# Explicit instruction orders for the prologue, the seam and the drain of a fused attention and FFN block

### What is the reference?

```python
q, k, v = (heads(Wq), heads(Wk), heads(Wv))            # heads(w): x @ w.T, 2 heads of 64
k = k / max(norm(k), 1e-12)
gamma, lam = sigmoid(Wg * k + bg), sigmoid(Wl * k + bl)
rho = (1.0 - lam) * gamma
def step(S, inp):
    S = rho_col * S + (1.0 - rho_col) * outer(v_t, k_t)
    y_t = einsum('bhv,bhvk->bhk', q_t, S)
x = layernorm(x + ys @ Wo.T)
# FFN, hidden width 352, every operand through fp4_quant_dequant (blocks of 16)
h = silu(fp4_linear(x, w_gate)) * fp4_linear(x, w_up)
x = layernorm(x + fp4_linear(h, w_down))
```

### What does the change do?

Every engine's parts become named functions (`k_proj`, `scan`, `max_x`, ...). The prologue (groups 0 to 3), the seam (group 6 to pair 6) and the drain (pairs 13 to 15) become written-out lists of calls, different on each engine; groups 4 to 7 use a new `step`, unrolled; the FFN in between keeps its `step2`, in a loop.

- Loads: x of groups 0 and 1 and two weight loads are issued from ScalarE's queue; the first projection no longer waits for the gate columns and the constants; eight warming matmuls (bf16, zeros) come ahead of it.
- FFN weights: divided by their scale on VectorE (before on GpSimd) and rounded by the method that x uses, with a square on ScalarE and two passes on VectorE; GpSimd does only the last product.
- Attention step: VectorE begins with the statistics; the small operations on `cum` come after the copy of v and the norm of k, and the scan of a group ends the step; the sums and output projection come a step later in TensorE's queue.
- PSUM in the FFN: both up products in banks 4 to 7, turned x and h and the down product in banks 2 and 3; the first two pairs turn x in banks 4 and 6.
- Drain: rounding and quantising of h of the last pair run on VectorE; judging whether the gates reach too far comes behind the last norm of h.

```diff
-        ps_up = [ps[:, 4:6, 0:FF], ps[:, 2:4, 0:FF]]
-        ps_ht = ps[:, 6:8, 0:3 * P]
-        ps_xt = ps[:, 6, 0:PT * P]
-        ps_dn = ps[:, 7, 0:PT * (P + 2)].rearrange("p (t n) -> p t n", t=PT)
+        ps_up = [ps[:, 4:6, 0:FF], ps[:, 6:8, 0:FF]]
+        ps_ht = ps[:, 2:4, 0:3 * P]
+        ps_dn = ps[:, 3, 0:PT * (P + 2)].rearrange("p (t n) -> p t n", t=PT)
+        def ps_xt(g, p):
+            return ps[:, 4 + 2 * p if isinstance(g, int) and g < 2 else 2, 0:PT * P]
...
         @block.tensor
-            pe.wait_ge(S["loaded_w"], 32)
-            pe.wait_ge(S["loaded_c"], 16)
+            pe.wait_ge(S["warm"], 1)
+            for _ in range(8):
+                pe.matmul(ps[:, 3, :], warm[:, 0:P], warm[:, :], start=True, stop=True)
+            pe.wait_ge(S["loaded_w"], 16)
...
+            def step(j, p):
+                o = p ^ 1
+                y_sums(j - 3, o)
+                scores(j - 2, p, 1)
+                k_proj(j, p)
+                scores(j - 2, p, 0)
+                o_proj(j - 3, o)
+                sum_squares(j, p)
+                turn_u(j - 2, p)
+                v_proj(j - 1, o)
+                q_proj(j, p)
...
         @block.scalar
+            act.dma_start(xT[:, 0, :], xT_d[:, 0:GW]).then_inc(S["loaded_x0"], 16)
+            act.dma_start(w_raw[:, 3:5, :], wu_d[0:2 * P, :].rearrange("(c p) k -> p c k", p=P)).then_inc(S["loaded_ffn"], 16)
+            act.wait_ge(S["pads"], 1)
+            act.dma_start(w_raw[:, 6:9, :].rearrange("p c k -> p (c k)")[:, 0:FF], wd_d).then_inc(S["loaded_ffn"], 16)
+            act.dma_start(xT[:, 1, :], xT_d[:, GW:2 * GW]).then_inc(S["loaded_x1"], 16)
...
+            def step(j, p):
+                o = p ^ 1
+                exp_fall(j - 3, o)
+                copy_q(j - 1, o)
+                exp_gam(j - 1, o)
+                exp_rho(j - 2, p)
+                exp_grow(j - 2, p)
+                exp_anchor(j - 2, p)
+                exp_lam(j - 1, o)
+                square_k(j, p)
+                log_decay(j - 1, o)
+                cross(j - 2, p, 1)
+                cross(j - 2, p, 0)
+                log_ss(j, p)
+                copy_u(j - 2, p)
+                root_k(j, p)
...
         @block.vector
+            def norm_w():
+                dve.wait_ge(S["w_iv"], 1)
+                v.tensor_tensor(blocks(w_flat), blocks(w_flat), over_blocks(w_inv[:, :]), ALU.mult).then_inc(S["w_nrm"], 1)
+            def sum_w():
+                dve.wait_ge(S["w_stepped"], 1)
+                v.scalar_tensor_tensor(out=wt_flat, in0=w_step_flat, scalar=STEP_BASE, in1=w_flat,
+                                       op0=ALU.add, op1=ALU.add).then_inc(S["w_summed"], 1)
+            def round_w():
+                dve.wait_ge(S["w_summed"], 1)
+                v.scalar_tensor_tensor(out=w_flat, in0=w_step_flat, scalar=STEP_BASE, in1=wt_flat,
+                                       op0=ALU.add, op1=ALU.subtract).then_inc(S["w_rnd"], 1)
...
+            def step(j, p):
+                o = p ^ 1
+                statistics(j - 3, o)
+                after(dve, "stat_done", j - 2)
+                copy_v(j - 1, o)
+                norm_k(j, p)
+                tail(j - 1, o)
+                middle(j - 1, o)
+                aggregate(j - 3, o)
+                centre(j - 1, o)
+                mark(j - 1, o)
+                norm_x1(j - 4, p)
+                gaps(j - 1, o)
+                write(j - 1, o)
+                fall_y(j - 2, p)
+                mask(j - 1, o, 1)
+                mask(j - 1, o, 0)
+                residual(j - 2, p)
+                scan(j, p)
...
+            max_w()
+            norm_k(0, 0)
+            pad_w()
+            copy_v(0, 0)
+            invert_w()
+            norm_w()
+            scan(0, 0)
...
+            scan(3, 1)
+            for j in range(4, GROUPS):
+                step(j, j % 2)
+            max_x(0, 0)
+            copy_v(7, 1)
+            pad(0, 0)
+            max_x(1, 1)
+            middle(7, 1)
+            statistics(5, 1)
...
+            max_h(5, 1)
+            for j in range(7, 10):
+                step2(j, j % 2, j // 2)
+            with dve.Fori(5, PAIRS // 2) as i:
+                step2(2 * i, 0, i)
+                step2(2 * i + 1, 1, i)
+            pad(16, 0)
+            scale(16, 0)
+            sum_h(13, 1)
+            invert_h(14, 0)
+            norm_h(14, 0)
+            product(15, 1)
+            max_h(15, 1)
+            sum_h(14, 0)
+            pad(17, 1)
+            scale(17, 1)
+            invert_h(15, 1)
+            norm_h(15, 1)
+            judge_reach()
+            sum_h(15, 1)
+            round_h(15, 1)
+            quantise_h(15, 1)
+            tell_far()
...
         @block.gpsimd
+            def step(j, p):
+                o = p ^ 1
+                grow_u(j - 2, p)
+                sum_logs(j - 1, o)
+                root_var(j - 3, o)
```

More of the change, by code:

```diff
@@ L229, in over_blocks, with x_cols, b_max, b_inv @@
             return scales.unsqueeze(2).to_broadcast([P, n, BLK])
[L231 to L256, removed]
+        def x_cols(g):
+            return xT[:, bass.ds(g, 1), :].rearrange("p g t -> p (g t)")
+        def b_max(b, p):
+            return first_max[:, b] if isinstance(b, int) and b < 2 else ps_max[p]
+        def b_inv(b, p):
+            return first_inv[:, b] if isinstance(b, int) and b < 2 else ps_inv[p]
+        def ffn_steps(eng, step):
+            for j in range(8):
                 step(j, j % 2, j // 2)
@@ L420, in step, with gate @@
+            def gate(g, p):
+                if isinstance(g, int) and g == 0 and not first_run:
+                    pe.wait_ge(S["gu_copied"], 2)
                     pe.wait_ge(S["k_normed"], GROUPS)
                     pe.wait_ge(S["q_copied"], GROUPS)
-                    for part in range(2):
-                        for c, (_, rows) in enumerate(CH):
-                            mm = pe.transpose(ps[:, part, c * P:c * P + rows], w_q[0:rows, 3 * part + c, :],
-                                              ident[0:rows, 0:rows])
@@ L426, in step @@
[L426 to L434 removed]
+                after(pe, "x_copied", g + 1)
@@ new lines, in step2 @@
+                if live2(j, 1):
+                    gate(j - 1, o)
+                    up(j - 1, o)
+            k_proj(0, 0)
+            sum_squares(0, 0)
+            v_proj(0, 0)
+            q_proj(0, 0)
+            k_proj(1, 1)
+            scores(0, 0, 1)
+            sum_squares(1, 1)
+            scores(0, 0, 0)
+            q_proj(1, 1)
+            k_proj(2, 0)
+            v_proj(1, 1)
+            sum_squares(2, 0)
+            turn_u(0, 0)
+            q_proj(2, 0)
+            y_sums(0, 0)
@@ new lines, in _ @@
+            scores(7, 1, 1)
+            y_sums(6, 0)
+            turn_x(0, 0)
+            turn_down_weight()
+            gate(0, 0)
+            up(0, 0)
+            turn_x(1, 1)
+            o_proj(6, 0)
+            gate(1, 1)
+            up(1, 1)
+            turn_u(7, 1)
+            y_sums(7, 1)
+            o_proj(7, 1)
+            turn_x(2, 0)
+            gate(2, 0)
+            up(2, 0)
+            turn_x(3, 1)
+            gate(3, 1)
+            up(3, 1)
+            turn_h0(0, 0)
@@ new lines, in _ @@
+            turn_h1(0, 0)
+            down(0, 0)
+            turn_x(4, 0)
+            turn_h1(1, 1)
+            gate(4, 0)
+            up(4, 0)
+            turn_h0(1, 1)
+            down(1, 1)
+            turn_x(5, 1)
+            turn_h1(2, 0)
+            turn_h0(2, 0)
+            gate(5, 1)
+            up(5, 1)
+            for j in range(7, 10):
+                step2(j, j % 2, j // 2)
+            with pe.Fori(5, PAIRS // 2) as i:
+                step2(2 * i, 0, i)
+                step2(2 * i + 1, 1, i)
@@ L500, in _ @@
+            down(11, 1)
+            turn_x(15, 1)
+            gate(15, 1)
+            turn_h1(12, 0)
+            turn_h0(12, 0)
+            up(15, 1)
+            down(12, 0)
+            turn_h0(13, 1)
+            turn_h1(13, 1)
+            down(13, 1)
+            turn_h1(14, 0)
+            turn_h0(14, 0)
+            down(14, 0)
+            turn_h0(15, 1)
+            turn_h1(15, 1)
+            down(15, 1)
+            count_far()
             with if_too_far(pe):
@@ L669, in _ @@
-            all_steps(act, step, step2)
+                    silu_gate(j - 1, o)
+            square_k(0, 0)
+            log_ss(0, 0)
+            root_k(0, 0)
+            exp_lam(0, 0)
+            exp_gam(0, 0)
+            copy_q(0, 0)
+            log_decay(0, 0)
+            square_k(1, 1)
+            square_w()
+            log_ss(1, 1)
+            root_k(1, 1)
+            exp_rho(0, 0)
+            exp_anchor(0, 0)
+            exp_grow(0, 0)
+            cross(0, 0, 1)
+            copy_q(1, 1)
@@ new lines, in _ @@
+            square_k(2, 0)
+            cross(0, 0, 0)
+            exp_gam(1, 1)
+            exp_lam(1, 1)
+            log_ss(2, 0)
+            copy_u(0, 0)
```

(311 more changed lines are left out.)

1058 lines of the change are left out of this document (554 added, 504 removed).

### Where does the old version spend its time?

The page is one execution under the profiler, slowest core; times in us unless marked ns, Lnnn a source line. Parts: engine busy times, 40 slices in busy tenths (PEclk is TensorE's granted clock), DMA queues, the critical chain, the costliest instruction groups (busy, mean ns, idle before and its releaser), DMA issues.

```text
span 225.1 us, 3807 instructions
## 1 busy us (share of the span) xinstructions
PE 178.2 (79%) x1019; PEld 122.4 (54%) x1019; DVE 183.7 (82%) x460; ACT 161.4 (72%) x350; POOL 120.8 (54%) x152
## 2 busy tenths in 40 slices
PE   0797799988999995858546799999898989877750
PEld 0133357654656663747323377777676767666640
DVE  0039999999999998983869999999999999999100
ACT  2155869696888876543055578999999999988772
POOL 0004564656527343552031656777878788859941
PEclk9999679999999999785958799999999999999997
DMA  5994000000000000000000000000000000000112
GB/s 178 322 305 118 0 0 4 0 1 3 0 0 0 0 0 1 4 0 0 0 0 0 0 0 6 21 5 24 23 23 23 23 23 23 23 23 25 38 40 55
DMA packets 7332, 7.52 MB, mean 33 GB/s; under 512 B 592, under 2 KB 5904, under 8 KB 7184
## 3 DMA queue, kind: packets, MB, share of 16 engines
q1 hardware_dynamic: 7312, 7.29, 10.7%
HBM read 5.20 MB, written 2.10 MB: 32 GB/s over the span
## 4 chain that ended last, share of the span: by engine, by line
DVE 57%; issue 16%; PE 13%; ACT 7%; DMA 2%; POOL 1%; DVEq 1%; SPq 1%; ACTq 0%; POOLq 0%
DVE cum L798 6%; DVE ps L943 6%; DVE ps L930 5%; DVE a_sb L766 3%; DVE x L817 3%; DVE mid L804 3%; DVE stats L788 2%; DVE x_norm L924 2%; DVE ps L890 2%; DVE ps L945 2%; DVE wr L849 2%; DVE x_sum L934 2%; DVE block_inv L928 2%; PE ps L459 2%; DVE v_sb L856 2%
## 5 line engine op out<-in xcount | busy, mean ns | idle before, releaser
L1074 POOL TENSOR_TENSOR h_round<-h_magic,h_sum 128x704 f32<-128x704 f32 x16 | 26.8, 1677 | 6.9 <-DVE h_sum L912 6.7
L459 PE MATMUL ps<-wdT,hqT 128*128 128x130 f32 (+1 forms) x192 | 27.1, 276 | 2.0 <-ACT hqT L658 2.0
L459 PEld LDWEIGHTS ps<-wdT,hqT 128*128 128x128 f32 (+1 forms) x192 | 25.0, 190 | 5.4 <-ACT hqT L658 2.6
L1052 POOL TENSOR_TENSOR b_q<-x_round,block_scale 128x256 f32<-128x256 f32 x16 | 9.9, 620 | 32.1 <-DVE x_round L937 32.1
L1026 POOL TENSOR_TENSOR u_sb<-wr,grow 128x256 f32<-128x256 f32 x16 | 11.3, 730 | 27.6 <-DVE wr L849 24.7
L486 PE MATMUL ps<-wgT,xqT 128*128 128x352 f32 x64 | 24.4, 508 | 1.4 <-ACT xqT L645 1.4
L490 PE MATMUL ps<-wuT,xqT 128*128 128x352 f32 x64 | 22.6, 478 | 0.7 <-DVE h_sum L912 0.7
L1058 POOL TENSOR_TENSOR b_q<-h_round,block_scale 128x704 f32<-128x704 f32 x16 | 22.2, 1385 | 0.2
L450 PE MATMUL ps<-consts,b_q 128*128 128x128 f32 (+1 forms) x96 | 13.9, 281 | 9.8 <-POOL b_q L1058 8.1
L361 PE MATMUL ps<-xT,wqkv 128*128 128x512 f32 (+1 forms) x16 | 11.5, 811 | 9.4 <-DMA gates<-gate_cols 6.0
L798 DVE TENSOR_TENSOR_SCAN cum<-log_gates 128x128 f32<-128x128 f32 x32 | 17.8, 617 | 0.7 <-ACT log_gates L550 0.4
(11 more groups left out here) (136 smaller groups left out, 518.1 us busy)
## 6 DMA issues: line engine op xcount, KB each, us to landing
out<-y_out SPq DMA_DIRECT2D x16, 128.0 KB, 1.8
xT<-x_by_feature SPq DMA_DIRECT2D x1, 1536.0 KB, 7.9
xT<-x_by_feature SPq DMA_DIRECT2D x2, 256.0 KB, 3.5
wqkv<-w_qkv SPq DMA_DIRECT2D x1, 192.0 KB, 2.4
consts<-const SPq DMA_DIRECT2D x1, 192.0 KB, 4.2
w_raw<-w_down SPq DMA_DIRECT2D x1, 176.0 KB, 3.9
w_raw<-w_gate SPq DMA_DIRECT2D x1, 128.0 KB, 3.3
w_raw<-w_up SPq DMA_DIRECT2D x1, 128.0 KB, 3.2
```

Source lines behind the costliest of these rows:

```text
L459: pe.matmul(ps_dn[:, t, :], hqT[0:rows, o, t, c, :], wdT[0:rows, c, :], start=(c == 0), stop=False, skip_group_check=True)
L1074: gp.tensor_tensor(h_round[:, :], h_magic[:, :, :].rearrange("p t f -> p (t f)"), h_sum[:, :, :].rearrange("p t f -> p (t f)"), ALU.subtra ...
```

### What were the times without the change?

| | |
|---|---|
| median of 3 runs | 225.99 us (224.22 to 226.78) |
| profiled execution | 226.88 us, span 225.1 us |
| VectorE (DVE) | busy 183.7 us, 82% of the span |
| TensorE (PE) | busy 178.2 us, 79% |
| ScalarE (ACT) | busy 161.4 us, 72% |
| GpSimd (POOL) | busy 120.8 us, 54% |
| chain that ended last | DVE 57%, issue 16%, PE 13%, ACT 7%, DMA 2% |

### What was expected?

The prediction took VectorE to bound the kernel from 12.6 us to near 204 us, idle only in prologue, seam and drain. Its terms summed as 226 - 5 - 3 + 2 - 4 - 5.5 - 3.5 = 207; it predicted 207.5 us, between 200 and 216.

### What happened to the run time?

Change in run time: -8.0%.

The kernel after takes 207.54 us (206.62 to 208.00) against 225.62 us: a ratio of 0.920, 95% interval 0.913 to 0.926. The profiled executions have spans of 205.5 and 225.1 us. Of some kernels in the experiments one or two of the four executions ran more than 1.5% above the fastest of that kernel; medians and ratios are of the others, and the ranges in brackets cover all.

A forecast was written before the change was run, and what follows sets the result against it.

The forecast's parts named there:

- The prologue's load and clock term: Prologue: first projection waits only for its weights and x, and four chained matmuls of 2.08 us near 1.12: about -5 us.
- The scans freed from GpSimd's weight passes: Prologue: weight normalisation leaves GpSimd, so scans of 3.08 and 2.50 us return to the usual 1.37: about -3 us.
- VectorE's own passes: Prologue: the weight normalisation passes taken from GpSimd now cost VectorE about +2 us.
- `mid` and the steady attention step: Attention: `mid`, held by GpSimd, is moved later; about 0.8 us a step goes, TensorE may take half back: -4 us.
- The seam: Attention to FFN: VectorE idled about 10 us between 90 and 117; interleaving first FFN pairs wins 5 to 6 us.
- The drain: Last pair: rounding and quantising on VectorE, -1.3 us, and judging the reach (2.1 us) moved: together -3.5 us.
- the judging of the reach: Drain: its 2.1 us move behind the last norm, counted within the drain's -3.5 us.
- The strongest way to a slower end: Attention steps and seam pairs: in-order queues stall, one engine waiting about 1.5 us more in each: 231 us; slower, chance 0.04.

### Why was the prediction right, and where its terms were off?

The time, 207.54 us, came out as forecast (207.5 us, from a sum of 207). Two things made the 18 us.

First, GpSimd held VectorE. VectorE is the busiest engine, and in the kernel before its operations on SBUF waited, inside their own durations, while GpSimd worked: the scans lost 6.9 us of busy time (17.8 to 10.9) and the four-column operation `mid` 5.7 us (7.6 to 1.9). Moving only `mid` away from GpSimd's sum gave 4.2 us; moving only the weight passes gave 4.0 us; with both and the new loads of the prologue the kernel before went to 215.0 us, 11.5 us less.

Second, the other 7.5 us came with the written orders, the new PSUM layout and the drain. By the windows about 5.5 of them lie in the seam, 1.5 in the four steady attention steps and 1.5 in the drain, while the written prologue costs 1.0. The seam went from 64.16 to 58.65 us, and VectorE's idle time in it fell from 8.7 to 3.3 us. That the order of the calls decides there is shown: with the calls of the two stages sorted one behind the other, and the rest of the new kernel as it is, it took 225.8 us, with 18.5 us of idle in the seam. But that is not the old order, which had some interleaving, so the 18.3 us of that run are a measure of how much the seam's order can cost, not of what this change won by it. No run has the old seam in the new kernel or the new PSUM layout by itself, so the banks' share of the 5.5 us is not known.

- The prologue's load and clock term (-5 us) was too large by about half. The first norm of k comes 2.7 us earlier: the first matmul starts 1.3 us earlier, the chain from it to the norm's input is 1.8 us shorter (6.40 to 4.62), and 0.56 us are lost again, because VectorE first takes the maxima of the FFN weights and begins the norm at 9.91 us though its input is ready at 9.35. The prediction counted four chained matmuls at the faster rate; only two pairs, the projection and the sum of squares, stand ahead of the first norm of k. Their faster rate was forecast and came (1.20 and 1.10 us for 2.08), but without the warming matmuls the kernel after takes 207.76 us, no measurable loss.
- The scans freed from GpSimd's weight passes (-3 us) were too few. Two were counted, of four: the excess over 1.37 us was 1.7, 2.4, 1.6 and 1.1 us, 6.9 in all. VectorE's own passes cost 2.5 us (2 forecast), so the net was 4.4 us of busy time where 1 was forecast; with the weight passes alone, which freed three of the scans, the time fell by 4.0 us.
- `mid` and the steady attention step (-4 us): right in mechanism and size. `mid` went from 0.96 to 0.16 us and the step from 9.39 to about 8.8 us, so about 0.25 us of the 0.8 a step did not come through. TensorE is busy in all of the 35.33 us there, which fits the forecast that it takes a part back; with `mid` alone set apart the step was 9.05 us.
- The seam (-5 to -6 us): the size was right, 5.5 us in the windows. The idle time behind it was overstated: between 90 and 117 us VectorE idled 7.1 us, not 10. TensorE's half-clock stretches, which the prediction left out, changed as well (mean clock 0.84 before, 0.91 after), and their share was not separated.
- The drain (-3.5 us) was too large: 1.5 us in the windows. The rounding on VectorE was right; from the last sum of h to the end it is 13.4 us and was 15.1. The step that failed is the judging of the reach, "2.1 us moves behind the last norm". Its 2.1 us were taken as lying on the path because VectorE was busy with them. But VectorE later waited 1.87 us for ScalarE's `h_magic` anyway, so most of it had slack at the old place, and at the new one GpSimd holds it for 1.0 us. Put back at its old place it made 207.58 us, no difference.

So the sum was right partly by luck, because its errors cancel: start and drain were 4.3 us too high, the scans less VectorE's own passes 3.4 us too low. The range and the direction rested on rows; the closeness of the middle did not.

The strongest way to a slower end, in-order queues stalling on the written lists, did not come for these lists. The run with the seam's calls sorted shows that it was real: the same work in another order took 18.3 us more.

### What carries over to other kernels?

A duration in the trace can hold a wait: when a four-column operation takes six times its neighbour's time, look at which operation of GpSimd ends at the same moment, and put operations that read PSUM beside GpSimd's long ones. Moving a pass from VectorE to GpSimd is not free for VectorE: here three passes on GpSimd held the scans for 5.8 us, and their replacement on VectorE cost 2.5. Where two stages meet, compare VectorE's work with the length of the stretch; the idle is what interleaving can win. Before counting an operation as on the path, look whether its engine waits for something else behind it. And a trace is one execution: look where its time lies among the kernel's others before a difference between two traces is given a cause.

### What did the runs show of the hardware?

- GpSimd and VectorE hold each other for whole instructions when both work on SBUF. In the kernel before, the scan that starts at 18.93 us, during GpSimd's pass (18.64 + 2.15 us), took 3.08 us: 1.86 of waiting and 1.22 of work. Held were scans, two-input operations on SBUF, small `tensor_scalar` operations and copies; masks, copies of v and norms of k, which have an input in PSUM, kept 0.66 to 0.69 us. It goes the other way too: in the kernel after, two of GpSimd's products, which took 0.73 us each on the mean in the kernel before, take 2.53 together beside a VectorE pass with two inputs in SBUF:

```profile
18.68 2.53 POOL L1589 TENSOR_TENSOR u_sb<-wr,grow 128x256 f32<-128x256 f32 x2 [2.10 <-DVE wr L1157]
19.13 1.49 DVE L1053 SCALAR_TENSOR_TENSOR w_t<-w_step,w_raw 128x1152 f32<-128x1152 bf16 x1
```

The Trainium skill states this in "SBUF — State Buffer", section "SBUF: two separate sides": the shared port pair is "an exclusive lock, not a bandwidth split", and the loser blocks for the whole instruction. The traces here agree: what is left of the scan after GpSimd's end, 1.22 us, is nearly the whole of a free one (1.37).
- TensorE's granted clock fell to its lower level (1.2 GHz, 0.50 of full) in the seam, after stretches in which TensorE had little to do. In the run with the seam taken apart TensorE worked 1.83 us in the 5 us from 85 on, with a clock of 0.76, and the clock is 0.56 from 90 on; it worked not at all from 100 to 105, with a clock of 0.62, and the clock is 0.50 from 105 on, although it then worked 4.87 of 5 us. Little work alone does not settle it: from 95 to 100, with 1.77 us of work, the clock was 1.00.
- The granted clock of the profile does not show a slow start. It reads 1.00 in the first 10 us with and without the warming matmuls, but the first two matmuls take 2.05 us together without them and 1.20 with them.
- The clock in the seam differs between executions. In the one of the kernel after it was 0.55 and 0.77 in the two stretches from 100 to 110 us; in the one without warming, which reached the last norm of k 1.15 us later, it was 1.00 in both, and pair 4 came 1.56 us earlier. What decides it was not isolated.
